# Self-attention products with a head's operands in one half of the partitions

**Trace summary.** How to read it: one execution, slowest core, us unless ns; L and a number is a source line. 1 busy time by engine, 2 the same in 40 slices (tenths; PEclk the granted TensorE clock), 3 DMA queues, 4 the chain that set the end, 5 groups by cost and what they waited for, 6 DMA issues and landing times. The chain is left out here.

```text
span 803.3 us, 12189 instructions
## 1 busy us (share of the span) xinstructions
PE 745.3 (93%) x4329; PEld 397.5 (49%) x4329; DVE 619.4 (77%) x1107; ACT 427.0 (53%) x879; POOL 150.2 (19%) x171
## 2 busy tenths in 40 slices
PE   8874797999999999999999997989999999999997
PEld 5431232333223333223333332258767999999986
DVE  4899687888998889999888863036754788888886
ACT  1552363676567776656777775951233333333353
POOL 2564000000000000000000000002314455555520
PEclk9986698899999999999999998999999999999999
DMA  7797331020000000000090000030001222222103
GB/s 207 197 284 214 65 106 40 2 67 27 27 2 1 1 2 1 1 1 1 5 301 1 1 1 2 1 112 4 1 1 42 83 82 82 82 82 82 41 1 105
DMA packets 27152, 47.32 MB, mean 59 GB/s; under 512 B 6112, under 2 KB 23008, under 8 KB 26336
## 3 DMA queue, kind: packets, MB, share of 16 engines
q1 hardware_dynamic: 25184, 43.94, 18.3%
q10 hardware_dynamic: 1920, 2.75, 1.2%
HBM read 38.16 MB, written 8.39 MB: 58 GB/s over the span
## 5 line engine op out<-in xcount | busy, mean ns | idle before, releaser
L496 DVE TENSOR_REDUCE part_max<-psum 128x1 f32<-128x512 f32 (+3 forms) x560 | 341.5, 669 | 54.8 <-PE psum L682 49.7
L601 ACT ACTIVATE probs<-psum 128x512 f32<-128x512 f32 (+3 forms) x640 | 293.7, 540 | 155.2 <-PE psum L707 154.2
L682 PE MATMUL psum<-k_stack,q_stack 96*128 96x512 bf16 (+4 forms) x640 | 214.8, 364 | 18.6 <-DVE psum L482 11.3
L707 PE MATMUL psum<-q_stack,k_stack 98*128 98x512 bf16 (+4 forms) x640 | 202.3, 357 | 13.2 <-DMA q_stack<-shift 11.5
L719 PE MATMUL psum<-probs,v_all 128*17 128x512 f32 (+3 forms) x1280 | 149.3, 539 | 0.3
L682 PEld LDWEIGHTS psum<-k_stack,q_stack 96*128 96x128 bf16 (+1 forms) x640 | 60.1, 99 | 171.6 <-DVE part_max L496 121.1
L707 PEld LDWEIGHTS psum<-q_stack,k_stack 98*128 98x128 bf16 (+1 forms) x640 | 60.9, 99 | 94.4 <-ACT probs L601 39.2
L890 POOL MEMSET eps<- 128x4 f32 x1 | 0.1, 102 | 459.2 <-POOLq L283 459.2
L1503 PE MATMUL psum<-ctx_part,qc_part 128*128 128x402 f32 x384 | 77.2, 350 | 1.8 <-PEq L875 1.8
L1579 PE MATMUL psum<-v_parts,p_part 128*128 128x512 f32 (+3 forms) x416 | 77.3, 342 | 0.0
L1503 PEld LDWEIGHTS psum<-ctx_part,qc_part 128*128 128x128 f32 x384 | 69.6, 189 | 3.3 <-issue 2.6
(11 more groups left out here) (146 smaller groups left out, 681.0 us busy)
## 6 DMA issues: line engine op xcount, KB each, us to landing
mask<-in_mask SPq DMA_DIRECT2D x16, 800.5 KB, 4.4
pieces<-k_stack SPq DMA_DIRECT2D x24, 256.0 KB, 4.7
q_stack<-pieces SPq DMA_DIRECT2D x24, 256.0 KB, 4.2
k_stack<-pieces SPq DMA_DIRECT2D x24, 256.0 KB, 4.5
x_sb<-in_x SPq DMA_DIRECT2D x4, 512.0 KB, 8.9
out<-x_sb SPq DMA_DIRECT2D x8, 256.0 KB, 2.2
q_stack<-in_ctxT SPq DMA_DIRECT2D x1, 1601.0 KB, 11.0
probs<-in_cos ACTq DMA_DIRECT2D x4, 256.0 KB
```

The source lines that it names most:

```text
L496: nc.vector.tensor_reduce(part_max[:, h:h + m, r, c:c + 1], src, axis=AX_X, op=ALU.max).then_inc(m_read, 1)
L601: nc.scalar.activation(probs[:, s % 2, h, col:BLK], s_bank[h][:, col:BLK], ACT.Exp, scale=ATTN_SCALE).then_inc(exp_done, 1)
L682: last = nc.tensor.matmul(out, q_stack[b][0:rows, g * G + h, r * P:(r + 1) * P], k_stack[c][0:rows, g * G + h, 0:keys], start=True, stop=True)
L707: nc.tensor.matmul(s_bank[h][:, col:BLK], k_stack[s // TPB][0:rows, g * G + h, (s % TPB) * P:(s % TPB + 1) * P], q_stack[b][0:rows, g * G ...
```

**Timings so far.**

| | before |
|---|---|
| median of three runs | 808.34 us |
| the profiled execution's span | 803.3 us |
| TensorE (PE) busy | 745.3 us, 93% |
| VectorE (DVE) busy | 619.4 us, 77% |
| ScalarE (ACT) busy | 427.0 us, 53% |
| GpSimd (POOL) busy | 150.2 us, 19% |
| transfers | 27152 packets, 47.32 MB |

**Computes.**

```python
q = rope((x @ wq).reshape(B, T, H, D)); k = rope(((x @ w_down) @ wk_up).reshape(B, T, H, D))
v = ((x @ w_down) @ wv_up).reshape(B, T, H, D)
scores = einsum('bqhd,bkhd->bhqk', q, k) / sqrt(D)
pages = arange(T) // 64
scores = where(pages[None, :] <= pages[:, None], scores, finfo.min)
out = einsum('bhqk,bkhd->bqhd', softmax(scores), v).reshape(B, T, E) @ wo
```

**Change tried.** The six products of pieces of a head are split into the three largest and the three smaller, 48 partitions each. Both sets of a head lie in the same half of the partitions: heads 0 and 1 of a group in rows 0 to 63, heads 2 and 3 in rows 64 to 127. The two sets stand in different slots of the free dimension. The mask rows go with the large set, the shift rows with the small one.

Maxima are taken from the three largest products alone. They are made for two heads at a time, one in either half, into two of the three banks (the banks go round), and the pair waits until both banks have been read. A score takes two products, large and small, summed in its bank; those of heads h and h + 2 alternate. The exponentials go in the order 0, 2, 1, 3. The loads of the stacks, the extra rows and the shift rows are split by half, with half the columns or rows in each. The number of entries by which the maxima run ahead is halved, as an entry is now two units. The order of the heads in the projections' columns is changed to match.

```diff
@@ -40,13 +40,40 @@
 ATTN_SCALE = float(D) ** -0.5
-Q_PIECES = [0, 0, 0, 1, 1, 2]
-K_PIECES = [0, 1, 2, 0, 1, 0]
-COPIES = len(Q_PIECES)
-TERM_ROWS = D * COPIES
+LARGE, SMALL = 0, 1
+Q_PIECES = [[0, 0, 1], [1, 0, 2]]
+K_PIECES = [[0, 1, 0], [1, 2, 0]]
+TERMS = len(Q_PIECES[0])
+COPIES = 2 * TERMS
+TERM_ROWS = D * TERMS
 SHIFT_ROWS = 2
-SHIFTED = TERM_ROWS + SHIFT_ROWS
-STACK = SHIFTED + TPB
+EXTRA_ROWS = [TPB, SHIFT_ROWS]
+KINDS = 2
+HALF_P = P // KINDS
+PER_KIND = H // KINDS
+STACK_LOADS = 2 * COPIES * KINDS
+EXTRA_LOADS = 2 * 2 * KINDS
+SHIFT_SENT = 16 * SHIFT_ROWS * KINDS
+def slot_of(g, h, part):
+    return part * PER_KIND + 2 * g + h % 2
+def rows_of(h, part, extra):
+    base = HALF_P * (h // 2)
+    return slice(base, base + TERM_ROWS + (EXTRA_ROWS[part] if extra else 0))
+HEAD_ORDER = [_g * G + 2 * _kind + _h for _kind in range(KINDS) for _g in range(NG) for _h in range(2)]
...
@@ -76,10 +104,13 @@
     row = H * BLK
     piece = io["pieces"][s, b, n]
-    for j in copies((Q_PIECES, K_PIECES)[s], n):
-        src = bass.AP(piece.tensor, piece.offset, [[row, D], [1, row]])
-        dst = rows[j:TERM_ROWS:COPIES, :, :].rearrange("p h t -> p (h t)")
-        dma.dma_start(dst, src).then_inc(loaded, 16)
+    for part in (LARGE, SMALL):
+        for m in copies((Q_PIECES, K_PIECES)[s][part], n):
+            for kind in range(KINDS):
+                src = bass.AP(piece.tensor, piece.offset + kind * PER_KIND * BLK, [[row, D], [1, PER_KIND * BLK]])
+                base = HALF_P * kind
+                dst = rows[base + m:base + TERM_ROWS:TERMS, part * PER_KIND:(part + 1) * PER_KIND, :]
+                dma.dma_start(dst.rearrange("p h t -> p (h t)"), src).then_inc(loaded, 16)
 def copies(order_of, n):
...
@@ -107,20 +143,27 @@
     return views
-TURN_LAG = 3
-AHEAD = [(10, 10), (14, 14), (18, 18), (24, 24)]
-def max_units(b):
-    units = [[(h, r, c, BLK, 0)] for c in range(b) for r in range(TPB) for h in range(G)]
+TURN_LAG = 2
+AHEAD = [(5, 5), (7, 7), (9, 9), (12, 12)]
+EXP_ORDER = [0, 2, 1, 3]
+EXP_AT = [EXP_ORDER.index(_h) for _h in range(G)]
+def max_pairs(b):
+    pairs = [[(h + 2 * kind, 1, r, c, BLK) for kind in range(KINDS)]
+             for c in range(b) for r in range(TPB) for h in range(2)]
     for r in range(TPB):
         keys = P * (r + 1)
-        per = BLK // keys
-        per = per if G % per == 0 else 1
-        units += [[(h + n, r, b, keys, n * keys) for n in range(per)] for h in range(0, G, per)]
-    return units
+        m = 2 if 2 * keys <= BLK else 1
+        pairs += [[(h + 2 * kind, m, r, b, keys) for kind in range(KINDS)] for h in range(0, 2, m)]
+    return pairs
 def self_attention(nc, ctx, io, keep, psum):
...
@@ -214,17 +257,15 @@
     rsum_done = sem("rsum_done")
     out_done = sem("out_done")
-    units = [max_units(b) for b in range(NB)]
+    pairs = [max_pairs(b) for b in range(NB)]
     steps = [TPB * (b + 1) for b in range(NB)]
     order = [(b, g) for b in range(NB) for g in range(NG)]
     stream = []
     for k, (b, _) in enumerate(order):
-        stream += [("unit", k, n) for n in range(len(units[b]))]
+        stream += [("pair", k, n) for n in range(len(pairs[b]))]
         if k:
-            stream.insert(len(stream) - len(units[b]) + TURN_LAG, ("turn", k - 1, 0))
+            stream.insert(len(stream) - len(pairs[b]) + TURN_LAG, ("turn", k - 1, 0))
     stream.append(("turn", len(order) - 1, 0))
     def cut(k):
@@ -232,9 +273,7 @@
         if k + 2 >= len(order):
             return len(stream)
         b, g = order[k + 2]
-        return stream.index(("unit", k + 2, 0)) + AHEAD[b][min(g, 1)] + 1
+        return stream.index(("pair", k + 2, 0)) + AHEAD[b][min(g, 1)] + 1
     parts = [stream[:cut(-1)]]
     for k, (b, g) in enumerate(order):
...
@@ -244,22 +283,25 @@
             part.insert(len(part) * (n + 2) // (len(done) + 2), ("out", kk, 0))
         parts.append(part)
     parts.append([("out", len(order) - 1, 0)])
-    starts = [sum(len(p) for p in parts[:n]) for n in range(len(parts))]
-    part_banks = [[1 if n == len(p) - 1 and n % 3 == 0 else n % 3 for n in range(len(p))] for p in parts]
-    bank_of = sum(part_banks, [])
-    def since(n, at):
-        at += starts[n]
-        return next((d for d in range(1, at + 1) if bank_of[at - d] == bank_of[at]), None)
+    table, used, last_read = [], 0, {}
+    for part in parts:
+        rows = []
+        for what, kk, n in part:
+            mine = [(used + j) % len(m_bank) for j in range(KINDS if what == "pair" else 1)]
+            free_after = max([last_read.get(j, 0) for j in mine])
+            rows.append((what, *order[kk], n, sum(map(len, table)) + len(rows), [m_bank[j] for j in mine], used,
+                         free_after))
+            for j in mine:
+                used += 1
+                last_read[j] = used
+        table.append(rows)
     def entries_of(b, g):
-        k = b * NG + g
-        for at, (what, kk, n) in enumerate(parts[k + 1]):
-            yield what, *order[kk], n, starts[k + 1] + at, since(k + 1, at), m_bank[part_banks[k + 1][at]]
+        return table[b * NG + g + 1]
     def s_base(b, g):
         return g * steps[b] + NG * sum(steps[:b])
...
@@ -331,8 +373,11 @@
                 sp.wait_ge(shift_done, index(b, g) * 2 + 2)
                 for n in range(SHIFT_ROWS):
-                    dst = q_stack[b][TERM_ROWS + n:TERM_ROWS + n + 1, g * G:(g + 1) * G, :]
-                    sp.dma_start(dst, shift[:, n, :]).then_inc(shift_sent, 16)
+                    for kind in range(KINDS):
+                        row = HALF_P * kind + TERM_ROWS + n
+                        first = slot_of(g, 2 * kind, SMALL)
+                        sp.dma_start(q_stack[b][row:row + 1, first:first + 2, :],
+                                     shift[kind * 2 * TPB:(kind + 1) * 2 * TPB, n, :]).then_inc(shift_sent, 16)
             def prefetch():
                 into = front_views(keep["q_stack"])
...
@@ -482,28 +527,26 @@
             nc.vector.memset(o_bank, 0.0).then_inc(o_cleared, 1)
             def maxima(entries):
-                for what, b, g, n, at, _, bank in entries:
+                for what, b, g, n, at, bank, first_read, _ in entries:
                     dve.wait_ge(m_ready, at + 1)
-                    if what == "unit":
+                    if what == "pair":
                         if n == 0:
                             dve.wait_ge(neg_max_done, index(b, g))
-                        unit = units[b][n]
-                        h, r, c, keys, _ = unit[0]
-                        m = len(unit)
-                        src = bank[:, 0:m * keys].rearrange("p (m k) -> p m k", m=m)
-                        nc.vector.tensor_reduce(part_max[:, h:h + m, r, c:c + 1], src, axis=AX_X,
-                                                op=ALU.max).then_inc(m_read, 1)
-                        if n == len(units[b]) - 1:
-                            dve.wait_ge(m_read, at + 1)
+                        for (h, m, r, c, keys), from_bank in zip(pairs[b][n], bank, strict=True):
+                            src = from_bank[:, 0:m * keys].rearrange("p (m k) -> p m k", m=m)
+                            nc.vector.tensor_reduce(part_max[:, h:h + m, r, c:c + 1], src, axis=AX_X,
+                                                    op=ALU.max).then_inc(m_read, 1)
+                        if n == len(pairs[b]) - 1:
+                            dve.wait_ge(m_read, first_read + KINDS)
                             nc.vector.tensor_reduce(neg_max[:, :], part_max[:, :, :, 0:b + 1], axis=AX_X, op=ALU.max,
...
@@ -596,8 +639,8 @@
                 if n >= 2:
                     act.wait_ge(pv_done, n - 1)
-                for h in range(G):
-                    act.wait_ge(s_ready, n * G + h + 1)
+                for h in EXP_ORDER:
+                    act.wait_ge(s_ready, n * G + EXP_AT[h] + 1)
                     nc.scalar.activation(probs[:, s % 2, h, col:BLK], s_bank[h][:, col:BLK], ACT.Exp,
                                          scale=ATTN_SCALE).then_inc(exp_done, 1)
...
@@ -671,42 +714,52 @@
                         last.then_inc(v_ready, 1)
             def maxima(entries):
-                for what, b, g, n, at, since_last, bank in entries:
-                    if since_last is not None:
-                        pe.wait_ge(m_read, at + (1 - since_last))
-                    if what == "unit":
-                        for h, r, c, keys, col in units[b][n]:
-                            out = bank[:, col:col + keys]
-                            rows = STACK if c == b else TERM_ROWS
-                            last = nc.tensor.matmul(out, q_stack[b][0:rows, g * G + h, r * P:(r + 1) * P],
-                                                    k_stack[c][0:rows, g * G + h, 0:keys], start=True, stop=True)
+                for what, b, g, n, at, bank, _, free_after in entries:
+                    if free_after:
+                        pe.wait_ge(m_read, free_after)
+                    if what == "pair":
```

(75 more changed lines are left out.)

**Forecast.** VectorE was taken to bound the kernel, TensorE close beside it. Half of VectorE's 49.7 us wait won, 25 less 3 for extra reductions, or 22 us, gave 787 us, range 767 to 812.

**Outcome.** New time over old: 1.0484, so slower.

The kernel with the change took 845.66 us (median of 4 runs, 843.66 to 847.88), the kernel before 807.82 us in the same comparison: a ratio of 1.0484, with a 95% interval of 1.0458 to 1.0510. It is 38 us slower, where 787 us had been forecast.

What follows compares the result with a forecast made beforehand.

Steps and rivals of the forecast that it cites:

- VectorE is the floor, and TensorE's relief can only shorten its waits: From 160 to 400 us VectorE is busy 218.9 of 240 us; its work does not shrink, only its wait comes back.
- Two products in the two halves of the rows overlap: Maxima products on TensorE: paired by row halves, 320 of 640 vanish behind a partner, some 80 us off TensorE's work.
- Half of VectorE's 49.7 us of waiting would be won: VectorE's wait for maxima products: half won, 25 us less 3 for more short reductions, or 22 us.
- Twice as many small transfers end no wait: Small transfers by DMA: twice as many were thought to cost nothing that ends a wait.
- The rival, a lower clock: TensorE, with less work, gets its lower clock more often; at 0.81 from 160 to 400 us, about 825 us; slower: 0.20.

**Why the prediction was wrong.**

The forecast was 787 us, and the changed kernel took 845.66 against 807.82.

**VectorE is the floor, and TensorE's relief can only shorten its waits: held in the longest block, not in the first.** The changed kernel's maxima products fell from 214.8 to 119.6 us of TensorE's time, and in the last of the four blocks of 512 queries that brought next to nothing. One group of four heads took 41.6 us before and 41.3 after. VectorE's groups for that group of heads (busy us, mean ns | idle us before), before and then after:

```profile
L496 DVE TENSOR_REDUCE part_max<-psum 128x1 f32<-128x512 f32 (+3 forms) x60 | 37.0, 676 | 4.6 <-PE psum L682 4.3
```
```profile
L539 DVE TENSOR_REDUCE part_max<-psum 128x1 f32<-128x512 f32 (+3 forms) x61 | 37.0, 665 | 4.1 <-PE psum L726 3.9
```

37.0 of some 41.5 us are reductions in both, and the 4.3 us of waiting only became 3.9. The step was read from the stretch from 160 to 400 us. From 80 to 160 us, in the first two blocks, VectorE was busy for 63.1 of 80 us before and 46.8 after: there it was no floor, and the chain from a group's maxima to its scores set the pace.

**Two products in the two halves of the rows overlap: held.** Four products of 512 columns take 0.60 us to the end of the last in the changed kernel; one alone takes 0.38. The warm-up rows that the step was read from show this poorly, as 24 products on alternating halves filled 5.5 us where 24 full ones filled 6.0. The Trainium skill, "TensorE: Matmul & The Clock Gate", "Part 3: Packing small matmuls — row/col tiling", says that products in different row groups run concurrently; this trace agrees with it.

**Half of VectorE's 49.7 us of waiting would be won: failed.** The wait rose to 70.0 us. By blocks it was 12.7, 6.6, 9.5 and 20.9 us before and 26.0, 14.6, 12.6 and 16.8 after, so only the longest block gave some back, 4 us. In the group above, VectorE waits 12 times in 60 reductions, at most 0.6 us each, and still 11 times after the change. That fits an order of work, with a weighing (1.05 us at the full clock) between two pairs, rather than a shortage of TensorE's throughput; this is argued from the trace and not isolated. Two runs bear on it. With each bank waited for alone most of the pairs' overlap was lost (172.3 us busy for the maxima products), and the kernel still took no longer (839.9 us). With all six products in the maxima, 64 us more of TensorE's busy time, it took 893.5 us: longer products were paid for, while shorter ones had brought nothing.

**Twice as many small transfers end no wait: failed, and this is the largest single piece.** A group's shift goes from VectorE's maxima into the query stack by DMA, and the scores wait for it. Splitting it by halves of the partitions made four sends of two, issued one behind the other on one queue in 2.73 us instead of 1.15. With two sends again and nothing else changed back, the kernel took 827.6 us instead of 845.7: 18 of the 38 us. The same split put into the kernel before cost 12 to 13 us (818.6 us against 806.3), all of it in the first block. The clock moved with the sends in both (from 160 to 240 us up from 0.86 to 0.92 with two sends, from 80 to 160 us down from 0.83 to 0.74 with four in the kernel before), so these prices may contain some of its cost. The Trainium skill, "DMA: Bandwidth & Descriptors", Rules for kernel authors, advises against two transfers to disjoint partition halves and for one transfer instead; its reason is that both halves go over the same DMA engines. The runs agree with the advice. What the trace shows as the cost is the issuing, 1.58 us longer with four sends.

**Not seen at all: the lag of the turn was counted in other units.** The maxima of a group are turned (transposed) on TensorE behind the first entries of the next group's list: three before, two after. But an entry is now two reductions, so the turn stands behind four instead of three. In the third group of the first block two weighings of 0.84 and 0.63 us, which ran behind the turn before, now ran ahead of it; it came 2.75 us after the last maximum where it came 1.20 us after it before. Together with two sends, a lag of one entry gave 816.6 us, another 11 us. The path from last maximum to first score of that group went from 5.06 us (before) to 7.51 (changed) and back to 4.31 with both edits. The lag was not changed without the sends.

**The rival, a lower clock: seen, but not shown as the cause.** The granted clock did fall, from 0.83 to 0.63 between 80 and 160 us and from 1.00 to 0.86 between 160 and 240, and the weighing of a step takes 1.91 us there where it takes 1.05 later. Between 160 and 400 us it was 0.93, and not the 0.81 that the rival supposed. The two edits of the path brought some 28 us back with the clock from 80 to 160 us still at 0.64, though in the second block it rose from 0.88 to 0.94. Filling part of TensorE's stops with useless products left the time where it was (843.9 us), and useless products all through the first two blocks raised the clock to 0.76 and 0.91 and the time to 852.4 us. How much the low clock adds to each slow group was not isolated. It remains a suspect for part of the loss: with both edits of the path, 19.0 us of the kernel before at a granted clock of 1.00, from the first block's last maxima to the second block's first ones, still took 23.9 us at 0.64.

**The main cause** is thus a longer dependent path, from a group's last maximum over the turn and the sends to its first score, in the first blocks, where a group of four to eight steps is too short to cover it: some 28 of the 38 us went when the path was shortened by these two edits (816.6 us against 805.0 for the kernel before beside it, a ratio of 1.0137 where it was 1.0484). Of the remaining 11 us, making scores two at a time behind one wait may account for 5, if costs add: that alone raised the kernel before from 806.3 to 811.4 us. The rest has no cause shown. The joint wait of a pair for both of its banks is not it: taking it away gave 6 us by itself (839.9) but nothing once the sends were two (826.6 against 827.6).

**What to carry to other kernels.**

A change that splits an operand by partitions also splits every small transfer that feeds it; look first for the transfer that a group's start waits on, and reach both parts with one access pattern. When entries of a hand-made order become larger, every lag counted in entries has to be set again, and measured in the shortest groups and not in the longest. An engine's idle time is a gain to be won only if the thing that ends it is work of the engine relieved, not its place in a chain.

**What the runs showed of the hardware.**

Four sends of the shift (one row by two heads by 512 each) took 2.73 us to issue on one queue, about 0.63 to 0.68 us each, and two took 1.15, some 0.58 each; with both rows 64 partitions apart in one access pattern a send cost no more (1.15 us for two). Products of constants put into the stops ahead of a transfer's arrival moved the clock of the stretch from 0.63 to 0.67 only, though it took 9.3 us out of TensorE's wait.
